# Eight-core masked attention: tile 0's values ahead of score 4, second value scale ahead of the last norm powers

### Which function is being tuned?

```python
h = jnp.maximum(_layernorm(x, axis=-1), 0.0)
cos = _l2norm(h) @ _l2norm(y).T
masked = cos + (1.0 - adj) * NEG
P = jax.nn.softmax(masked, axis=-1)
return x + 0.5 * (P @ y) + 0.5 * h
```

### Which lines change?

It moves calls in the programs of four engines. TensorE does tile 0's values before score 4; ScalarE makes tile 0's high values before `y_hi(1)`; VectorE makes tile 0's low values before `y_lo(1)`, and those of tiles 1 to 3 before tile 2's mask; GpSimd makes the second scale before y's last powers (`y_scales(6)`) and batch 6, and the absences of tile 18 earlier.

```diff
@@ gpsimd
             absences(17)
+            absences(18)
             fold(1)
+            scale(1)
             y_scales(6)
             to_unit(6)
-            absences(18)
-            scale(1)
             absences(20)
@@ scalar
             weights_hi(0)
-            y_hi(1)
             act.wait_ge(y_scale_done, 1)
             v_hi(0, 1)
+            y_hi(1)
             exp_scores(2)
@@ vector
             weights_lo(0)
+            v_lo(0, 1, 1)
             y_lo(1)
-            v_lo(0, 1, 1)
             weights_lo(1)
+            v_lo(1, BATCH, 2)
             mask(2)
-            v_lo(1, BATCH, 2)
@@ tensor
             keep_warm(scores[4], 3)
-            score(4)
             for t in range(MT):
@@ tensor, in that loop, behind tile t's values
                 if t == 0:
+                    score(AHEAD - 1)
                     score(AHEAD)
                     turn(2)
```

### What did one profiled run look like?

The page is one execution under the profiler, slowest core; times in us unless marked ns, Lnnn a source line. Parts: engine busy times, 40 slices in busy tenths (PEclk is TensorE's granted clock), DMA queues, the critical chain, the costliest instruction groups (busy, mean ns, idle before and its releaser), DMA issues.

```text
span 67.5 us, 1625 instructions; the slowest of 8 cores (66.9 to 67.5 us)
## 1 busy us (share of the span) xinstructions
PE 57.7 (86%) x552; PEld 39.3 (58%) x552; DVE 55.8 (83%) x135; ACT 53.2 (79%) x137; POOL 47.8 (71%) x65
## 2 busy tenths in 40 slices
PE   0069979979999999999996999999999999999500
PEld 0023434526677777787763776877686667798400
DVE  0067689899998999989998599999989999997650
ACT  5119679997799999998679799499999999973100
POOL 5901966797849449999999999999999998000020
PEclk9999999999999999999999999999999999999996
DMA  0696899999999899999997300000000000000003
GB/s 0 230 244 108 149 193 315 352 394 352 403 374 253 253 309 355 340 333 345 352 318 294 143 0 0 0 10 0 0 0 0 0 0 10 0 0 0 0 22 138
DMA packets 3608, 11.11 MB, mean 165 GB/s; under 512 B 400, under 2 KB 656, under 8 KB 3600
## 3 DMA queue, kind: packets, MB, share of 16 engines
q1 hardware_dynamic: 3600, 11.01, 51.4%
HBM read 10.75 MB, written 0.26 MB: 163 GB/s over the span
## 4 chain that ended last, share of the span: by engine, by line
PE 50%; ACT 21%; DVE 14%; issue 5%; DMA 5%; DVEq 1%
PE sums L668 7%; PE sums L670 7%; PE sums L671 7%; PE scores L686 6%; PE scores L637 6%; ACT squares_y L339 6%; ACT scores L354 6%; PE scores L643 5%; PE scores L640 5%; DMA x_sb<-x 5%; ACT w_hi L365 4%; DVE scores L497 3%; DVE w_lo L504 3%; PE turned L679 3%; PE scores L647 3%
## 5 line engine op out<-in xcount | busy, mean ns | idle before, releaser
L668 PE MATMUL sums<-v,w_hi 128*128 128x129 f16 x128 | 23.4, 220 | 0.3 <-DVE sums L488 0.3
L670 PE MATMUL sums<-v,w_hi 128*128 128x128 f16 x128 | 23.5, 222 | 0.0
L671 PE MATMUL sums<-v,w_lo 128*128 128x129 f16 x128 | 23.4, 218 | 0.0
L504 DVE SCALAR_TENSOR_TENSOR w_lo<-scores,w_hi 128x512 f16<-128x512 f32 x32 | 21.9, 683 | 1.3 <-ACT w_hi L365 0.6
L365 ACT ACTIVATE w_hi<-scores 128x512 f16<-128x512 f32 x32 | 19.1, 598 | 1.4 <-DVE scores L497 1.3
L354 ACT ACTIVATE scores<-scores 128x512 f32<-128x512 f32 x32 | 19.2, 599 | 0.0
L668 PEld LDWEIGHTS sums<-v,w_hi 128*128 128x128 f16 x128 | 12.4, 96 | 3.1 <-issue 0.5
L670 PEld LDWEIGHTS sums<-v,w_hi 128*128 128x128 f16 x128 | 12.4, 97 | 2.7
L637 PE MATMUL scores<-xt_hi,yt_hi 128*128 128x512 f16 x32 | 12.2, 380 | 1.0 <-DVE w_lo L504 0.7
L671 PEld LDWEIGHTS sums<-v,w_lo 128*128 128x128 f16 x128 | 12.7, 99 | 0.0
L257 POOL TENSOR_SCALAR absent<-adj 128x512 bf16<-128x512 f32 x17 | 11.4, 679 | 1.6 <-DMA adj<-adj_t 1.5
(11 more groups left out here) (83 smaller groups left out, 77.9 us busy)
## 6 DMA issues: line engine op xcount, KB each, us to landing
adj<-adj_t SPq DMA_DIRECT2D x15, 512.0 KB, 16.9
y_sb<-y SPq DMA_DIRECT2D x3, 512.0 KB, 10.6
y_sb<-y SPq DMA_DIRECT2D x2, 256.0 KB, 4.5
adj<-adj_t SPq DMA_DIRECT2D x2, 256.0 KB, 9.3
x_sb<-x SPq DMA_DIRECT2D x1, 256.0 KB, 3.1
out<-result SPq DMA_DIRECT2D x2, 128.0 KB, 1.8
```

Source lines behind the costliest of these rows:

```text
L504: dve.scalar_tensor_tensor(w_lo[:, t % W_SLOTS, :], weights_of(t), PSCALE, w_hi[:, t % W_SLOTS, :], ALU.mult, ALU.subtract).then_inc(lo_re ...
L668: pe.matmul(bank[:, o:o + ACC_W], hi, high, start=(t == 0 and j % PER_BANK == 0), stop=False, skip_group_check=True)
L670: pe.matmul(bank[:, o:o + D], hi, low, start=False, stop=False, skip_group_check=True)
L671: return pe.matmul(bank[:, o:o + ACC_W], lo, high, start=False, stop=(t == MT - 1), skip_group_check=True)
```

### How long did it take before?

| | |
|---|---|
| time, median of 3 | 69.88 us (69.86 to 69.96) |
| the profiled execution's own time | 69.23 us |
| its span, slowest core (all cores) | 67.5 us (66.9 to 67.5) |
| PE, PEld busy | 57.7, 39.3 us |
| DVE, ACT, POOL busy | 55.8, 53.2, 47.8 us |

### What did the forecast say?

The prediction took TensorE after 36 us as the bound, set by when VectorE and ScalarE let the score matmul at 36.03 us start. Sum: 69.88 + 0.38 - 0.05 = 70.2 us, range 69.4 to 70.5.

### What happened to the run time?

Run time went up by 0.95%.

| | before | after |
|---|---|---|
| time, median of 6 runs | 69.87 us | 70.60 us (70.22 to 72.02) |
| the profiled execution's own time | 69.23 us | 70.22 us |
| its span, slowest core (all cores) | 67.5 us (66.9 to 67.5) | 68.4 us (67.6 to 68.4) |

The kernel became slower: the ratio of the times is 1.0095, with a 95% interval of 1.0065 to 1.0125. The predicted direction was right, the size was half: 70.2 us was forecast, and 70.6 us lies just outside the range.

What follows compares the result with a forecast made beforehand.

Steps and rivals of the forecast that it cites:

- TensorE is full after 36 us: TensorE's rows from the score matmul at 36.03 us to the tail: no gap, so that matmul's start sets the end.
- TensorE starts its values earlier and gains 0.33 us: Start of the kernel: tile 0's value matmuls run from about 14.8 us, score 5 near 16.15 instead of 16.48.
- ScalarE comes 0.38 us late: y_hi(2) on ScalarE moves from 17.77 to 18.15 us; the whole 0.38 us was expected at 36 us.
- the head: Start of the kernel: TensorE gains 0.33 us, ScalarE's y_hi(2) comes 0.38 us late; only the lateness counts at 36 us.
- The early second scale: Takes away VectorE's 0.78 us wait at 38.52, where TensorE doesn't wait; y's last powers end near 39.2 us; worth nothing.
- takes off 0.05 us without a reason: Last term of the forecast sum: minus 0.05 us, with no place in the kernel named.
- The other side: Floor at 31.22 us, stretched to 1.21, falls clear of GpSimd's fold; 0.69 us wait goes; about 69.4 us; faster: chance 0.29.

### Why was the prediction right in direction and half in size?

**Main cause.** Most of the 0.73 us comes from GpSimd, in a move that the prediction gave no price. The change puts the 0.6 us of tile 18's absences ahead of fold 1, an add of GpSimd that reads two tensors from SBUF. VectorE's low values of tiles 12 to 15 (the low halves of y's scaled rows), which also read both inputs from SBUF, are held until that fold ends: 1.71 us instead of 1.13, on every core. The next mask and weights stand behind them, and the score matmul of tile 17, from which TensorE runs on without a long gap to its last score, waits 1.23 us instead of 0.69. With those absences alone put back behind the fold the kernel took 70.05 us instead of 70.60; with a wait that keeps the fold off these values they took 0.74 us, and the kernel 69.96 us.

Point by point:

- *TensorE is full after 36 us, and the end is set by the score that waits there for VectorE.* Right. The wait is where the loss appears: from that score to the last one it took 22.26 us before and 22.17 us after.
- *TensorE starts its values earlier and gains 0.33 us.* The score of tile 5 started 3.17 us after ScalarE's first w_hi instead of 3.44, a gain of 0.27 us, and it was worth nothing, as forecast, because TensorE then waits longer.
- *ScalarE comes 0.38 us late, because tile 2's mask stands behind the low values of tiles 1 to 3, and the whole of it reaches 36 us.* The lateness was 0.37 us. At the score 0.28 us was left when the head was changed alone (70.05 us against 69.87, ratio 1.0013 to 1.0089), so this term gives the right direction by itself, but not the size. With GpSimd's part still out and that mask also put back ahead of the low values the trace lost the lateness, but the time did not fall (70.03 us, beside 69.54 for the kernel before), so the trace carries this term and the times don't settle its price.
- *The early second scale takes away a wait of VectorE where TensorE doesn't wait, so it is worth nothing.* This step failed. It was GpSimd's whole part in the sum, and the absences, moved with the scale, weren't priced at all. The scale was judged by deadlines alone, that is, by who waits for its output. Those held: y's last powers ended at 39.17 us, where 39.2 was forecast, and no wait of TensorE for GpSimd shows after 36 us. What an instruction does to VectorE while it runs was left out. GpSimd's part alone moved the score by 0.61 us, twice the head's 0.28, and the kernel with it took 70.83 us. TensorE did wait there a little: before, the score of tile 20 started 1.42 us after that of tile 19, right behind a w_lo of VectorE, and in every kernel with tile 18's absences moved it started 1.34 us after it. The sum also takes off 0.05 us without a reason; no run isolates it.
- *The other side: the floor of y's last squared norms, a small VectorE instruction held by a fold, falls clear of it, and the 0.69 us wait goes.* The prediction saw the right mechanism on one instruction, the floor of 1.21 us, as a matter of how the phases fall. On the slowest core the floor shrank to 0.62 us, but it still ended with that fold, as on every core, and the wait grew. The next fold held the values four VectorE instructions on, already 1.14 us before where they need 0.74, and its shift could have been read from the diff: one absence of 0.6 us more ahead of the fold, so 0.6 us more of hold.

A smaller part lies in the tail: the early second scale lets GpSimd idle about 2 us, its last add slides into the low values of tiles 28 to 31 (1.19 us instead of 0.75), and the tail, from the last score matmul to the first result, grows from 5.89 to 6.03 us. With the second scale put back the trace lost this too, but the median was 70.72 us (4 runs, 70.35 to 71.66), so its price in time is not shown.

The Trainium skill, "SBUF — State Buffer", section "SBUF: two separate sides", says that a GpSimd instruction that reads SBUF and a VectorE instruction with two SBUF inputs take turns at one pair of ports: whichever starts first has it for its whole instruction, and the other one stands still. The traces agree: the low values of tiles 12 to 15 ended 0.54 to 0.57 us after the fold that held them, in every kernel where one did, and took 0.73 or 0.74 us where the fold waited for them.

### What carries over to other kernels?

Price a move on GpSimd twice: by who waits for its output, and by which VectorE instructions with both inputs in SBUF it will now overlap. Look for instructions of one form whose durations differ within a trace (here 0.74, 1.13 and 1.71 us); the excess is a hold that no view of waits lists. A small instruction moved off the critical path can cost its whole length if it pushes the instruction that holds: here 0.6 us of absences started the score of tile 17 0.60 us later (23.58 us after the first w_hi with them ahead of the fold, 22.98 us with them behind it).

### What did the runs show of the hardware?

The hold works both ways, and only for some forms. GpSimd's power of 128 x 8 took 1.64 us when no low values ran beside it and 2.09 us when they did; its fold took 1.27 us alone and 1.75 us when low values had started just before. VectorE's mask and w_lo, of the same 128 x 512 but with one input in PSUM, stayed within 0.67 to 0.70 us whatever GpSimd did. The small floor of 128 x 8, with one input, was held as well: 0.62 or 1.20 us, depending on how far fold 0 had come, where the same form took 0.16 us with no fold beside it.
